# A graph layer and a Mamba-2 block on eight cores: the instruction order of four engines rewritten, and a chunk's zero-padded matmuls turned into pairs of half width

**Profile.** The page is one execution under the profiler, slowest core; times in us unless marked ns, Lnnn a source line. Parts: engine busy times, 40 slices in busy tenths (PEclk is TensorE's granted clock), DMA queues, the critical chain, the costliest instruction groups (busy, mean ns, idle before and its releaser), DMA issues.

```text
span 219.0 us, 3236 instructions; the slowest of 8 cores (213.1 to 219.0 us)
## 1 busy us (share of the span) xinstructions
PE 182.7 (83%) x920; PEld 120.5 (55%) x920; DVE 149.8 (68%) x447; ACT 128.2 (59%) x326; POOL 92.4 (42%) x128
## 2 busy tenths in 40 slices
PE   0029679896899899999997989599999949899983
PEld 0014235554355544544546667486878628688973
DVE  0453566666576834288189999968289996976893
ACT  2224446766557912549976997815677834978310
POOL 7330111111232632002462445804384864768662
PEclk9999999999589999999999999855589996999999
DMA  5899999999870000000200020000011100200102
GB/s 115 280 359 324 327 288 362 287 309 347 304 263 14 0 4 0 0 0 1 46 3 1 0 49 3 0 0 0 0 39 27 32 1 3 48 1 0 52 20 78
DMA packets 11153, 21.84 MB, mean 100 GB/s; under 512 B 1152, under 2 KB 4352, under 8 KB 11136
## 3 DMA queue, kind: packets, MB, share of 16 engines
q1 hardware_dynamic: 11136, 21.65, 31.7%
HBM read 19.55 MB, written 1.05 MB: 94 GB/s over the span
## 4 chain that ended last, share of the span: by engine, by line
PE 39%; DVE 27%; DMA 15%; issue 8%; ACT 4%; SPq 3%; POOL 2%; POOLq 0%; DVEq 0%; ACTq 0%
DMA work<-in_adj_t 15%; PE bank L1200 9%; PE bank L1234 6%; DVE graph L924 4%; DVE graph L974 3%; PE bank L1247 2%; PE bank L1350 2%; PE bank L1294 2%; DVE Mx L954 2%; DVE state L965 2%; DVE xdtb L938 2%; PE bank L1353 2%; PE bank L1351 2%; PE bank L1356 2%; DVE ch L880 2%
## 5 line engine op out<-in xcount | busy, mean ns | idle before, releaser
L1200 PE MATMUL bank<-graph,xd 128*128 128x512 f32 x80 | 42.4, 675 | 5.7 <-DVE xd L786 5.7
L760 DVE TENSOR_TENSOR graph<-graph,work 128x512 f32<-128x512 f32 (+7 forms) x26 | 22.3, 864 | 19.3 <-DMA work<-in_adj_t 19.2
L514 ACT ACTIVATE graph<-graph 128x512 f32<-128x512 f32 (+7 forms) x26 | 19.9, 767 | 23.7 <-DVE graph L760 23.6
L352 POOL TENSOR_TENSOR rsd<-deg,half 128x1 f32<-128x1 f32 x16 | 9.5, 596 | 52.0 <-DVE deg L773 52.0
L924 DVE SCALAR_TENSOR_TENSOR graph<-graph,w_late 128x512 f32<-128x512 f32 x36 | 30.4, 848 | 0.5 <-ACT graph L575 0.3
L1214 PE MATMUL bank<-ident,graph 128*128 128x128 f32 x120 | 15.9, 277 | 17.7 <-ACT graph L514 15.8
L1200 PEld LDWEIGHTS bank<-graph,xd 128*128 128x128 f32 x80 | 16.3, 217 | 23.7 <-issue 19.7
L1214 PEld LDWEIGHTS bank<-ident,graph 128*128 128x128 f32 x120 | 13.5, 141 | 24.8 <-issue 17.5
L524 ACT ACTIVATE graph<-bank 128x512 f32<-128x512 f32 (+3 forms) x36 | 18.7, 529 | 9.9 <-PE bank L1214 9.8
L1294 PE MATMUL bank<-xnT,w_late 128*128 128x512 f32 x40 | 23.0, 662 | 0.0
L1234 PE MATMUL bank<-graph,xd 128*128 128x512 f32 x48 | 22.4, 598 | 0.0
(11 more groups left out here) (113 smaller groups left out, 388.5 us busy)
## 6 DMA issues: line engine op xcount, KB each, us to landing
graph<-in_adj SPq DMA_DIRECT2D x5, 448.0 KB, 11.0
work<-in_adj_t SPq DMA_DIRECT2D x5, 448.0 KB, 12.8
graph<-in_adj SPq DMA_DIRECT2D x5, 384.0 KB, 14.8
work<-in_adj_t SPq DMA_DIRECT2D x5, 384.0 KB, 13.3
graph<-in_adj SPq DMA_DIRECT2D x5, 320.0 KB, 10.9
work<-in_adj_t SPq DMA_DIRECT2D x5, 320.0 KB, 11.6
graph<-in_adj SPq DMA_DIRECT2D x6, 256.0 KB, 6.7
work<-in_adj_t SPq DMA_DIRECT2D x6, 256.0 KB, 7.0
```

The costliest lines, as they stand in the source:

```text
L514: a_.activation(cols, cols, ACT.Relu, accum_out=rsp[:, j, slot:slot + 1]).then_inc(relu_done, 1)
L760: v_.tensor_tensor(cols, cols, at[n % RING][:, 0:(b - a) * P], ALU.add).then_inc(added, 1)
L1200: ins = t_.matmul(p_lap[q][:, :], xd[:, k, :], S_[:, k, q * LT:(q + 1) * LT], start=(k == 0), stop=(k == KT - 1))
```

**Timings so far.**

| | before |
|---|---|
| time, median of three runs | 222.04 us |
| time of the profiled execution | 220.59 us |
| its span, slowest core | 219.0 us (the eight cores: 213.1 to 219.0) |
| PE busy | 182.7 us, 83% |
| DVE busy | 149.8 us, 68% |
| ACT busy | 128.2 us, 59% |
| Pool busy | 92.4 us, 42% |
| chain that ended last, by engine | PE 39%, DVE 27%, DMA 15%, issue 8% |
| of it, lines of `chunk_out` (L1350, L1351, L1353, L1356) | 2% each |
| ScalarE table loads after 80 us | 8, of 1283 ns each |

**Task.**

```python
x = x + gnn(layernorm(x), W, adj)             # x: 8 x 2048 x 128
x = x + mamba2(layernorm(x), ...)

# gnn
A_norm = relu((A + A.T) * 0.5)                # 2048 x 2048
d = sum(A_norm, axis=1) ** -0.5
out = relu((I - d[:, None] * A_norm * d[None, :]) @ (H @ W))

# mamba2: z, xBC, dt = x @ W_in; a causal convolution of 4 taps and silu on xBC
# 16 chunks of 128 tokens, 4 heads of 64, state 64
Lmat = exp(segsum(dA))
Y_diag = einsum('bcln,bcsn,bhcls,bcshp->bclhp', Cc, Bc, Lmat, xdt)
states = einsum('bcln,bhcl,bclhp->bchpn', Bc, exp(A_cum[..., -1:] - A_cum), xdt)
# over the chunks:  h = h * exp(A_cum[..., -1]) + states
Y_off = einsum('bcln,bchpn,bhcl->bclhp', Cc, prevs, exp(A_cum))
Y = (Y_diag + Y_off + xh * D) * silu(z)
out = rms_norm(Y) * norm_w @ W_out @ W_lin + b_lin
```

**Patch.** The padded buffer `xdtb` becomes a plain one of five blocks of 64 columns. In `chunk_out` the six matmuls that had zero-padded weights take 64 weight columns each and write 64 partitions of PSUM, in three pairs for the lower and the upper half; the two matmuls with the carried state come last instead of between them, and the wait for `ce_done` moves down to them. The loops that set the order on DVE, ACT, Pool and PE become flat lists of calls, one entry per piece, mirror, strip, link or tap, in another order throughout. Of the strips of rows 8 to 15, two of strips 1 to 3 come before the first graph weights; strip 2 of row 5 comes late. Loads and stores keep their order, the gates stay on the engines they were on, and the call that touches a ScalarE table ahead of its use stands at other places.

```diff
--- before.py
+++ after.py
...
-        xdtb = sb("xdtb", [P, 2, 2 * H * HD + 2 * DS])
-        xdtp = xdtb[:, :, :].rearrange("p a (h d) -> p a h d", h=H + 1)
-        Bp = xdtb[:, :, (2 * H - 1) * HD:]
+        xdtb = sb("xdtb", [P, 2, H + 1, HD])
...
+        def gated(j, t):
+
+            return (gate_done[j], t + 1) if t < POOL_GATES else (late_gate_done[j], t + 1 - POOL_GATES)
...
-                if j == 0:
-                    g_.memset(xdtb[:, :, :], 0.0).then_inc(consts_pool, 1)
-
-
-            pool.wait_ge(lap_mm, 1)
-            for j in range(3):
-                ins = g_.memset(xraw[j][:, 0:PAD], 0.0)
-            ins.then_inc(pads_done, 1)
+
+            def clear_pads():
+
+                pool.wait_ge(w_mm, 1)
+                for j in range(3):
+                    ins = g_.memset(xraw[j][:, 0:PAD], 0.0)
+                ins.then_inc(pads_done, 1)
...
             fall_l(0, 0)
             exp_e(0, 0)
             exp_l(0, 0)
             table(ACT.Silu, 0)
+            silu_z(0, 1)
             silu_x(0, 0)
-            fall_l(0, 1)
-            silu_z(0, 1)
+            silu_x(0, 2)
             norm2(1)
             silu_x(0, 1)
             silu_z(0, 0)
             normed_t(1)
-            silu_x(0, 2)
-            table(ACT.Exp, 1)
+            exp_e(0, 1)
             exp_dt(1)
-            exp_l(0, 1)
-            exp_e(0, 1)
+            fall_l(0, 1)
             graph_product(2)
             tap3(1, 0)
-            graph_product(3)
+            exp_l(0, 1)
+            fall_l(0, 2)
             tap3(1, 2)
+            exp_l(0, 2)
...
+            masked_g(0, 0)
+            decayed_g(0, 0)
             steps_in(1)
-            masked_g(0, 0)
-            links(1, 0, 3)
+            link(1, 0)
+            link(1, 1)
+            link(1, 2)
+            link(1, 3)
+            link(1, 4)
+            link(1, 5)
+            link(1, 6)
+            link(1, 7)
             operands(0, 0)
-            links(1, 3, 6)
-            decayed_g(0, 0)
-            links(1, 6, 8)
-            conv_taps(1, 0, 2)
-            links(1, 8, 11)
-            conv_taps(1, 0, 1)
-            cum_parts(1, 0, 1)
-            conv_taps(1, 0, 0)
...
-            def into_product(k):
+            def mirror(m):
+
+                k, i0, i1 = ORDER[m]
+                pe.wait_ge(relu_done, piece_with(i1 - 1, k) + 1)
+                if m == WC_SLOT:
+                    pe.wait_ge(wc_done, 1)
+                wait(pe, mir_done, m - 3)
+                for i in range(i0, i1):
+                    ins = t_.transpose(p_mir[m % 4][:, (i - i0) * P:(i - i0 + 1) * P],
+                                       S_[:, i, k * P:(k + 1) * P], ident[:, :])
+                ins.then_inc(mir_mm, 1)
+
+            def product(k, *qs):
 
                 pe.wait_ge(diag_done, k + 1)
                 pe.wait_ge(xd_done, k + 1)
-                for q in range(LQ if k < PROMPT else 1):
+                for q in qs:
                     ins = t_.matmul(p_lap[q][:, :], xd[:, k, :], S_[:, k, q * LT:(q + 1) * LT],
                                     start=(k == 0), stop=(k == KT - 1))
-                return ins
...
+                    if k == KT - 1:
+                        ins.then_inc(lap_mm, 1)
+
+            def out_weights():
+
+                pe.wait_ge(wc_in, 16)
+                wait(pe, mir_done, WC_SLOT - 3)
+                for i in range(2):
+                    ins = t_.matmul(p_mir[WC_SLOT % 4][:, i * P:(i + 1) * P], woT[:, i * P:(i + 1) * P], wl,
+                                    start=True, stop=True)
+                ins.then_inc(wc_mm, 1)
...
             def chunk_out(h, c):
 
                 n, cb = START[h] + c, (START[h] + c) % 2
-                pe.wait_ge(m_done, n + 1)
-                pe.wait_ge(ce_done, n + 1)
+                pe.wait_ge(xdt_done, n + 1)
                 wait(pe, yst_done, n)
                 wait(pe, state_done, n)
+                pe.wait_ge(m_done, n + 1)
                 if n == 0:
                     pe.wait_ge(gT_done, 2)
                 for j in range(2):
-                    y = p_y[:, j * P:(j + 1) * P]
-                    xp = xdtb[:, cb, :]
-                    t_.matmul(y, xp[:, 4 * j * HD:4 * j * HD + P], Mx[:, cb, 2 * j, :], start=True, stop=False)
-                    t_.matmul(y, xp[:, (4 * j + 1) * HD:(4 * j + 1) * HD + P], Mx[:, cb, 2 * j + 1, :],
-                              start=False, stop=False)
-                    t_.matmul(y, state[:, cb, j, :], CE[:, cb, j, :], start=False, stop=True)
+                    for hh in range(2):
+                        half_y = p_y[hh * HD:(hh + 1) * HD, j * P:(j + 1) * P]
+                        t_.matmul(half_y, xdtb[:, cb, 2 * j + hh, :], Mx[:, cb, 2 * j + hh, :], start=(j == 0), stop=False,
+                                  skip_group_check=True)
                 pe.wait_ge(xdd_done, n + 1)
                 for hh in range(2):
-                    ins = t_.matmul(p_y[:, 2 * P:3 * P], Bp[:, cb, (1 - hh) * DS:(1 - hh) * DS + P],
-                                    xdd[:, cb, hh, :, :].rearrange("p j d -> p (j d)"), start=(hh == 0), stop=(hh == 1))
+                    t_.matmul(p_y[hh * HD:(hh + 1) * HD, 2 * P:3 * P], xdtb[:, cb, H, :],
+                              xdd[:, cb, hh, :, :].rearrange("p j d -> p (j d)"), start=False, stop=True, skip_group_check=True)
+                pe.wait_ge(ce_done, n + 1)
+                for j in range(2):
+                    ins = t_.matmul(p_y[:, j * P:(j + 1) * P], state[:, cb, j, :], CE[:, cb, j, :], start=False, stop=True,
+                                    skip_group_check=True)
                 ins.then_inc(mid_mm, 1)
...
-            late_strips(1, 8, 9)
+            mirror(0)
+            product(0, 3)
+            mirror(1)
+            product(0, 1)
+            product(1, 3)
+            mirror(2)
+            product(0, 0)
+            out_weights()
+            product(0, 2)
+            product(1, 2)
+            mirror(3)
...
+            product(15, 0)
+            product(5, 2)
             gnn_weights(0)
-            late_strips(1, 9, 16)
-            late_strips(2, 8, 9)
+            product(14, 1)
+            product(12, 1)
+            product(11, 3)
+            product(9, 3)
+            product(13, 1)
+            product(11, 1)
+            product(10, 1)
             normed(0)
-            late_strips(2, 9, 10)
+            product(8, 1)
             steps(0)
             project(0, 0)
-            late_strips(2, 10, 12)
+            product(9, 1)
             project(0, 2)
             cum_sums(0)
-            late_strips(2, 12, 14)
+            product(15, 1)
             parts_t(0)
             project(0, 1)
+            gnn_weights(1)
             decay_l(0, 0)
             decay_e(0, 0)
-            gnn_weights(1)
-            late_strips(2, 14, 16)
-            late_strips(3, 8, 9)
+            product(9, 2)
+            product(10, 2)
             project(0, 4)
+            product(12, 2)
             decay_l(0, 1)
-            late_strips(3, 9, 12)
+            decay_e(0, 1)
+            product(14, 2)
+            product(13, 2)
             project(0, 3)
             normed(1)
-            decay_e(0, 1)
+            chunk_in(0, 0)
+            steps(1)
+            product(15, 2)
+            project(1, 0)
+            product(13, 3)
+            chunk_in(0, 1)
+            decay_e(0, 2)
             decay_l(0, 2)
-            late_strips(3, 12, 13)
-            steps(1)
-            chunk_in(0, 0)
-            project(1, 0)
-            late_strips(3, 13, 16)
             project(1, 2)
             cum_sums(1)
-            decay_e(0, 2)
-            chunk_in(0, 1)
             chunk_out(0, 0)
+            chunk_in(0, 2)
             parts_t(1)
+            project(1, 1)
+            gnn_weights(2)
             decay_l(0, 3)
             decay_e(0, 3)
-            gnn_weights(2)
-            project(1, 1)
-            chunk_in(0, 2)
+            chunk_out(0, 1)
+            project(1, 4)
             chunk_in(0, 3)
+            decay_e(1, 0)
+            product(10, 3)
...
```

More of the change, by code:

```diff
@@ L44 @@
 PROMPT = 8
+WC_SLOT = 6
 SPRAY = 16
@@ L108, in mirrors_for, with piece_with @@
     return max([n + 1 for n, m in enumerate(ORDER) if m[0] == k], default=0)
+def piece_with(j, i):
+    return next(n for n, (row, a, b) in enumerate(PIECES) if row == j and a <= i < b)
 def sum_slots(j):
@@ L260, in gnn_mamba @@
         gx_done, decay_done, state_done = sem("gx_done"), sem("decay_done"), sem("state_done")
-        gate_done, sq_done = ([sem(f"{n}{j}") for j in range(2)] for n in ("gate_done", "sq_done"))
+        gate_done, late_gate_done, sq_done = ([sem(f"{n}{j}") for j in range(2)] for n in ("gate_done", "late_gate_done", "sq_done"))
         sq_sum, ss_mm, ss_done = sem("sq_sum"), sem("ss_mm"), sem("ss_done")
@@ L347, in _, with scales @@
             g_.tensor_copy(identb[:, :], ident[:, :]).then_inc(consts_pool, 1)
-            for j in range(KT):
```

(308 more changed lines are left out.)

522 lines of the change are left out of this document (249 added, 273 removed).

**Outcome.** The kernel now needs 3.5% less time.

The changed kernel takes 214.44 us, the median of four runs (213.26 to 214.62), beside 222.01 us of the kernel before. The ratio is 0.9645, with a 95% interval of 0.9604 to 0.9685: 3.5% faster. Its profiled execution took 213.26 us, with a span of 211.7 us on the slowest core.

What follows compares the result with a forecast made beforehand. The prediction held the load to bind up to 64 us, then no engine throughout but a chain alternating between PE and DVE; gains of 3, 3 and 2 us gave 222 - 8 = 214 us, range 206 to 222.5.

Steps and rivals of the forecast that it cites:

- Little before the end of the load: Up to 64 us, where the load binds at 298 GB/s, little was expected from the new order.
- The chunk's end, 3 us gained: Last pair's padded passes in 16 chunks: two 64-column halves side by side take 3 us off the end, at most 6.5.
- The clock, 3 us gained: From 120 to 156 us, clock 0.78: graph product strips as filler may hold it, 3 us, up to 5.9.
- Fewer waits from the order, 2 us: The new order of DVE, ACT and Pool was estimated to save 2 us of waits.
- The other side, 225 us: Two more 1.28 us table loads, late strips delaying groups three and four some 2 us, no overlap; slower had chance 0.19.

**Why the prediction came out right, and where its sum was wrong.**

The main cause of the 3.5% is the new order of the four lists. With the new order alone, and the zero-padded chunk's end put back, the kernel took 211.2 us, 5.2% less than before (interval 4.6 to 5.9%); with the new chunk's end alone in the old order it took 224.4 us, no measurable difference (ratio 1.0039, interval 0.9895 to 1.0184). The forecast of 214 us met the measured 214.4 us, but through terms that were wrong in ways that cancel. That the sum met the time so closely is luck; that the gain would lie behind the load, and that the halves would overlap, is not.

**Little before the end of the load: right.** The first graph weights start at 80.7 us before and 79.7 us after on the slowest cores, and the gain is earned behind them.

**The chunk's end, 3 us gained: right on PE, wrong at the end of the run, where it cost 3.2 us.** The mechanism on PE was right: the two halves of 64 columns run side by side, a pass takes 0.06 us instead of 0.11 us at full clock, and a chunk's end falls from 1.9 to 2.0 us to about 1.4 us. The Trainium skill says the same under "TensorE: Matmul & The Clock Gate", in the section on packing small matmuls: outputs in distinct column groups let matmuls run in the array at once; the trace agrees, with 0.49 us for eight passes. What failed is the step from PE time to the end. I took the share of the chain that those lines had, 8%, as time that comes off if they shrink. In the old order nothing came off, though PE had 5.7 us less to do, and in the new order the change from the old chunk's end to the new one, narrow pairs and moved waits together, cost 3.2 us (211.2 to 214.4 us). It was lost where the clock had fallen: up to the fourth group's graph weights, at full clock, the changed kernel is 1.3 us ahead of the one with the old end, and from there to the end it loses 5.4 us (slowest cores).

The new end does lower the clock. With the old one the cores ran at a mean of 0.987 in the new order, with the new one at 0.927; in the old order 0.947 and 0.904. With the narrow pairs kept and 0.77 us of matmuls that nothing reads added to each chunk's end the clock came back to 0.98 or more, so it is the shorter work that lowers it. What PE did behind the fall took nearly twice as long: a chunk's end of the new kind takes 2.7 us at half clock, longer than the 1.9 to 2.0 us of the old kind at full clock. That this cost the 3.2 us is inferred and not shown: the filler brought the clock back but not the time (213.5 to 215.3 us).

How the 3.2 us divide between the width and the moved waits stays open: padded weights in the new sequence took 212.4 to 212.6 us, and its interval overlaps both others. In the traced executions, from the first graph weights to the end, the moved waits cost 2.1 us (clock 0.987 to 0.974) and the narrow width 0.7 us (0.974 to 0.927). By the estimate below, 4.6 us for 0.04 of clock, the fall that came with the width would alone cost some 5 us; so at an equal clock the shorter passes would have gained some 4 to 5 us, near the 3 us of the forecast. No run shows this by itself.

**The clock, 3 us gained: wrong for the kernel as changed.** Its mean clock is 0.927, lower than the 0.947 before. The prediction named both forces, strips of the graph product as filler and shorter matmuls with more idle time, and gave the first the upper hand. The filler works: with five strips moved back in front, PE was busy for 16.60 of the 20 us from 120 us on instead of 18.37 us, the clock there fell to 0.77 instead of 1.00, and the kernel took 222.5 us. But the new chunk's end undid it: with the old one put back alone the clock is 0.987. The 5.9 us between a quick and a slow core of the kernel before, which bounded this term, were not all of the clock either: 1.5 us of them lie ahead of the first graph weights (80.7 and 79.2 us).

**Fewer waits from the order, 2 us: much too small.** The order alone is worth some 12 us (5.2% of 223.65 us). At full clock, and so without any help of it, the second group's step sums start 4.6 us earlier, counted from the first graph weights (35.4 us, then 30.8 us). An estimate of how much the clock adds: before, a core at clock 0.967 took 133.9 us from the first graph weights to its end, one at 0.929 138.3 us, so 0.04 of clock are worth some 4.6 us; the order with the old chunk's end has 0.04 more clock than before, and is 9.2 us shorter over this part. So by this estimate about half is waits and half is clock; no run holds the clock fixed. I had priced the lists as a sum of small waits, where they work together: moving five strips forward in the new order lost 8 us, and moving five back in the old order gained nothing (224.5 us), because there the second sums wait for DVE's step sizes with the strips (1.22 us) and without them (1.02 us, after 1.45 us for ACT).

**The other side, 225 us: did not come**, though two of its parts did. Ten table loads of 1.28 us are on ACT instead of eight, and strips reach into the second and third group; the loads did not stop the gain, and the late strips were part of its cause.

**What to carry to other kernels.**

Where no engine is full, time taken from one engine is not time taken from the end; change the width and the order of the work apart from each other, since here the order was worth 5% and the chunk's end with the cheaper matmuls cost 1.5%. Work without a deadline, such as the last strips of an earlier product, is best kept back until PE would otherwise wait, where the other engines' lists bring the critical sums forward too: in the new order it let those sums go first and held the clock, in the old order it gained nothing. When matmuls get cheaper, look at the granted clock before the busy time.

**What the runs showed of the hardware that was not expected.**

The clock's first fall came without a long pause of PE. In the changed kernel, on core 2, PE was busy for 18.37 of the 20 us before 140 us, and its longest wait there was 0.99 us; the clock still went to half at about 143 us, for some 10 us. The second fall, at about 170 us and for some 20 us, came behind a wait of 1.82 us. With the padded chunk's end PE was busy for 19.24 of 20 us on the slowest core, and the fall at the same place in the program lasted some 4 us; on core 5 the mean clock of the whole span was 1.00. The Trainium skill, in the section on the HAM clock gate of "TensorE: Matmul & The Clock Gate", says that idle PE is throttled to half and that activity releases it; the two levels agree with these rows, but ahead of the first fall PE was not idle beyond the short waits named.

Filler is not free even where it holds the clock. A core of the filled kernel whose clock was 1.00 over the whole span took 128.9 us from its first graph weights to its end, a core of the kernel with padded weights in the same sequence, at a clock of 0.997, took 126.5 us. Of these 2.4 us an estimate accounts for 2.1: a chunk's end took 2.02 us with the filler and 1.89 us with padded weights, 0.13 us more for each of 16 chunks.
